# State-space scan: decays in PSUM, input products a step ahead with every fourth on GpSimd, a later sum in 64x64 pieces

## The edit

- The decays are written to PSUM (4 banks). The input products are written to SBUF, in three buffers, and each is made before the scan of the step ahead of it; every fourth (n = 3, 7, 11, 15) is made by GpSimd. The states `h_st` have four buffers.
- The rows of B and C also go to DRAM (`core.bc`) in the stage ahead. A DMA brings each row of C, and the row of B of every fourth step, back spread over 128 partitions. The bf16 rows `m.cs`, their matmul and ScalarE's copy are gone; the bf16 parts of B alone are made.
- TensorE adds up four steps later instead of two. The identity is cut in 64x64 blocks: four matmuls of 64 rows by 64 columns by 512 elements instead of two of 128x128. For the second half the two blocks of 64 channels change places, so that the four matmuls lie in four different quarters of the array.
- `D * x` is a first matmul of each chunk with a diagonal matrix as weights (`skip_w`, made once by ScalarE), on both halves. `finish` is three multiplications of the gate with PSUM, after the fourth step of the next chunk.
- Room for it: `expert_m8` is cut to its used part, and `wfin` is allotted later.

The core of the diff:

```diff
@@ state_space_inputs @@
+                sp.wait_ge(s["xproj_out"], NB)
+                for q in range(2):
+                    sp.dma_start(core.bc[q * NS:(q + 1) * NS, :], xd[64 + 32 * q:64 + 32 * q + NS, :]).then_inc(s["bc_out"], 16)
+                sp.wait_ge(s["bc_out"], 32)
                 sp.wait_ge(s["split"], 3)
                 for q in range(3):
                     sp.dma_start(m.bs[q * NS:(q + 1) * NS, :], parts[q][64:64 + NS, :]).then_inc(s["stacked"], 16)
-                    sp.dma_start(m.cs[q * NS:(q + 1) * NS, :], parts[q][96:96 + NS, :]).then_inc(s["stacked"], 16)
...
+                    if q == 0:
+                        dve.wait_ge(s["bc_out"], 32)
@@ state_space_scan @@
+    EVERY, DEEP, LAG = 4, 4, 4
+    Q = P // 2
+    BY_DVE = NS - NS // EVERY
...
+        inp = [a.rearrange(half, h=HALVES) for a in (room_tm[:, 2, :], room_tm[:, 3, :], third[:, :])]
+        h_st = [a.rearrange(half, h=HALVES) for a in (room_cm[:, 0, :], room_cm[:, 1, :], extra[0][:, :], extra[1][:, :])]
...
+        decay = [core.ps[:, 2 * u * BANK:(2 * u + 2) * BANK].rearrange("p (h b n) -> p h b n", h=HALVES, b=2)
+                 for u in range(2)]
+        b_bc, y_ps = [bank(4), bank(5)], [bank(6), bank(7)]
...
+                def load_c(c, n):
+                    if c is not first or n >= DEEP:
+                        sp.wait_ge(s["hc"], c * NS + n - DEEP + 1)
+                    sp.dma_start(c_row[n % DEEP], core.bc[NS + n, chunk(c)].partition_broadcast(P)).then_inc(c_in[n % DEEP], 16)
...
                 def spread(c, n):
+                    if by_pool(n):
+                        return
+                    d = dve_step(c, n)
+                    if c is not first or n >= 2:
+                        wait_turn(pe, s["input"], d - 1, core.passed)
+                    pe.matmul(b_bc[(n - n // EVERY) % 2], m.pick[:, n, :], m.bs[:, chunk(c)], start=True, stop=True)\
+                        .then_inc(s["b_bc"], 1)
+
+                def quarters(rows, stop):
                     for h in range(HALVES):
+                        for q in range(2):
+                            r, o = q * Q, (q ^ h) * Q
+                            last = pe.matmul(y_ps[h][o:o + Q, :], core.ident[r:r + Q, r:r + Q], rows[r:r + Q, h, :],
+                                             start=False, stop=stop)
+                    return last
+
+                def add_up(c, n, constant):
+
+                    if n == 0:
+                        if not constant:
+                            wait_turn(pe, s["y_read"], c * 3, core.passed)
+                        for h in range(HALVES):
+                            pe.matmul(y_ps[h], skip_w[:, h, :], m.xc[:, h, chunk(c)], start=True, stop=False)
+                    if constant:
+                        pe.wait_ge(s["hc"], c * NS + n + 1)
+                    else:
+                        wait_turn(pe, s["hc"], c * NS + n + 1, core.passed)
+                    quarters(hc[n % 2], n == NS - 1).then_inc(s["summed"], 1)
...
+                with pe.Fori(1, NB) as c:
                     for n in range(NS):
                         spread(c, n)
+                        if n >= LAG:
+                            add_up(c, n - LAG, False)
                         else:
+                            add_up(c - 1, n + NS - LAG, False)
...
@@ VectorE @@
+                def product(c, n):
+                    if by_pool(n):
+                        return
+                    d = dve_step(c, n)
+                    dve.wait_ge(s["b_bc"], d + 1)
+                    if n == 0 and c is not first:
+                        wait_turn(dve, s["h"], c * NS, core.passed)
+                    elif n >= 3:
+                        wait_turn(dve, s["h"], c * NS + n - 2, core.passed)
+                    dve.tensor_tensor(inp[n % 3], m.dtx[:, :, chunk(c)], over(b_bc[(n - n // EVERY) % 2], 1, HALVES), ALU.mult)\
+                        .then_inc(s["input"], 1)
...
+                def steps(c):
+                    product(c, 0)
+                    for n in range(NS):
+                        if n == LAG and c is not first:
+                            finish(c - 1, c * NS)
+                        if n < NS - 1:
+                            product(c, n + 1)
+                        scan(c, n)
+
+                def finish(c, all_summed):
+
+                    dve.wait_ge(s["summed"], all_summed)
+                    g = m.gate[:, 0, chunk(c)]
+                    dve.tensor_tensor(g, g, y_ps[0], ALU.mult).then_inc(s["y_read"], 1)
+                    for q in range(2):
+                        r, o = q * Q, (1 - q) * Q
+                        g = m.gate[r:r + Q, 1, chunk(c)]
+                        dve.tensor_tensor(g, g, y_ps[1][o:o + Q, :], ALU.mult).then_inc(s["y_read"], 1)
@@ GpSimd @@
+                def steps(c):
+                    for n in range(NS):
+                        if n % EVERY == 1:
+                            make_input(c, n + 2)
+                        weigh(c, n)
```

More of the change, by code:

```diff
@@ L731, in _ @@
                 dve.wait_ge(s["xproj_out"], NB)
-                rest = xd[64:P, :]
+                rest = xd[64:64 + NS, :]
                 for q in range(3):
-                    chain(dve.tensor_copy(parts[q][64:P, :], rest))
+                    chain(dve.tensor_copy(parts[q][64:64 + NS, :], rest))
+                    if q == 0:
+                        dve.wait_ge(s["bc_out"], 32)
                     if q < 2:
-                        chain(dve.tensor_tensor(rest, rest, parts[q][64:P, :], ALU.subtract))
+                        chain(dve.tensor_tensor(rest, rest, parts[q][64:64 + NS, :], ALU.subtract))
                 dve.sem_inc(s["split"], 3)
@@ L741, in _ @@
                     if h == 1:
-                        dve.wait_ge(s["stacked"], 96)
+                        dve.wait_ge(s["stacked"], 48)
                     dve.wait_ge(s["dt_v"], (h + 1) * NB)
@@ L754, in state_space_scan @@
 def state_space_scan(nc, core, m):
-    with stage(nc, core, "scan", "b_bc", "c_bc", "c_sb", "cleared", "decay", "input", "h", "hc", "summed", "y_read",
-               "chain") as (s, buf):
+    EVERY, DEEP, LAG = 4, 4, 4
+    Q = P // 2
+    BY_DVE = NS - NS // EVERY
+    with stage(nc, core, "scan", "b_bc", "cleared", "skip", "decay", "input", "input_p", "h", "hc", "summed", "y_read",
+               *(f"c_in{q}" for q in range(DEEP)), "b_in") as (s, buf):
         room_tm = core.xn_tm[:, :, :].rearrange("p j c -> p (j c)").rearrange("p (q n) -> p q n", q=4)
@@ L763, in state_space_scan @@
         half = "p (h n) -> p h n"
-        decay = [room_tm[:, u, :].rearrange("p (h b n) -> p h b n", h=HALVES, b=2) for u in range(2)]
-        h_st = [room_cm[:, u, :].rearrange(half, h=HALVES) for u in range(2)]
+        extra = [buf(f"h{u}", [P, 2 * BANK]) for u in range(2)]
+        third = buf("in2", [P, 2 * BANK])
+        c_row = [room_tm[:, q // 2, q % 2 * BANK:(q % 2 + 1) * BANK] for q in range(DEEP)]
+        inp = [a.rearrange(half, h=HALVES) for a in (room_tm[:, 2, :], room_tm[:, 3, :], third[:, :])]
+        h_st = [a.rearrange(half, h=HALVES) for a in (room_cm[:, 0, :], room_cm[:, 1, :], extra[0][:, :], extra[1][:, :])]
         hc = [room_cm[:, 2 + u, :].rearrange(half, h=HALVES) for u in range(2)]
-        c_sb = [buf(f"c{u}", [P, BANK]) for u in range(2)]
+        b_row = buf("b", [P, BANK])
+        skip_w = buf("skip_w", [P, HALVES, P])
+        c_in = [s[f"c_in{q}"] for q in range(DEEP)]
         def bank(n):
@@ L773, in chunk, with by_pool, dve_step, pool_step @@
             return bass.ds(c * BANK, BANK)
-        b_bc, c_bc, y_ps = [bank(0), bank(1)], [bank(2), bank(3)], [bank(4), bank(5)]
-        inp = core.ps[:, 6 * BANK:8 * BANK].rearrange(half, h=HALVES)
+        decay = [core.ps[:, 2 * u * BANK:(2 * u + 2) * BANK].rearrange("p (h b n) -> p h b n", h=HALVES, b=2)
+                 for u in range(2)]
+        b_bc, y_ps = [bank(4), bank(5)], [bank(6), bank(7)]
+        def by_pool(n):
+            return n % EVERY == EVERY - 1
+        def dve_step(c, n):
+            return c * BY_DVE + n - n // EVERY
+        def pool_step(c, n):
+            return c * (NS // EVERY) + n // EVERY
         with nc.Block(no_gpsimd_drain=True) as block:
@@ L781, in _, with load_b, loads @@
                 zero_last(core, sp)
+                def load_c(c, n):
+                    if c is not first or n >= DEEP:
+                        sp.wait_ge(s["hc"], c * NS + n - DEEP + 1)
+                    sp.dma_start(c_row[n % DEEP], core.bc[NS + n, chunk(c)].partition_broadcast(P)).then_inc(c_in[n % DEEP], 16)
+                def load_b(c, n):
+                    if c is not first or n >= EVERY:
+                        sp.wait_ge(s["input_p"], pool_step(c, n))
+                    sp.dma_start(b_row[:, :], core.bc[n, chunk(c)].partition_broadcast(P)).then_inc(s["b_in"], 16)
+                def loads(c):
+                    for n in range(NS):
+                        if n % EVERY == 0:
```

(102 more changed lines are left out.)

15 lines of the change are left out of this document (7 added, 8 removed).

## What the kernel has to compute

```
h[n, t] = exp(dt[t] * A[n]) * h[n, t-1] + (dt[t] * x[t]) * B[n, t]
y[t]    = sum over n of C[n, t] * h[n, t]  +  D * x[t]
out[t]  = y[t] * silu(z[t])
```

## Where the time went without the edit

| | before |
|---|---|
| time, median of 3 runs | 2189.25 us (2185.25 to 2190.44) |
| the profiled execution: its own time | 2192.07 us |
| the profiled execution: its span | 2190.3 us |
| busy: PE, DVE, ACT, POOL | 66%, 60%, 38%, 40% |
| first and last start of a scan instruction | 702.4 us, 1192.6 us |
| one chunk late in the stage (821 to 882 us), busy of 61 us | PE 41.73, DVE 58.33, ACT 30.80, POOL 36.67 |
| TensorE's granted clock in that chunk | 0.97 of full speed |

### One profiled run, no edit

One profiled execution on the slowest core, in us unless ns is written; L12 is line 12 of the kernel. 1 busy time (PEld: TensorE's weight loads), 2 busy tenths in 40 slices (PEclk: granted clock), 3 DMA queues, 4 the chain that ended last, 5 costly groups with the idle time before them and its releaser, 6 DMA issues. The chain is left out here.

```text
span 2190.3 us, 32978 instructions
## 1 busy us (share of the span) xinstructions
PE 1447.5 (66%) x8520; PEld 1056.0 (48%) x8521; DVE 1319.6 (60%) x2771; ACT 841.6 (38%) x1878; POOL 878.6 (40%) x765
## 2 busy tenths in 40 slices
PE   4489632995283666677666342955379916999993
PEld 2379532994131222222222331944369913899993
DVE  5389850334787999999998780318523376432334
ACT  2189511442255544444443011423223312654441
POOL 1010065553100666666665055532745500561551
PEclk7599755997595999999999655975589955899997
DMA  4600211223001000000000211224122232111224
GB/s 162 269 2 1 87 44 56 69 65 101 9 0 15 1 0 0 0 0 0 0 0 0 76 51 31 62 60 142 50 64 69 56 77 109 34 55 32 70 68 115
DMA packets 108449, 115.02 MB, mean 53 GB/s; under 512 B 17114, under 2 KB 93503, under 8 KB 107760
## 3 DMA queue, kind: packets, MB, share of 16 engines
q1 hardware_dynamic: 90960, 83.49, 12.6%
q0 software_dynamic: 17408, 30.60, 4.3%
HBM read 59.35 MB, written 59.11 MB: 54 GB/s over the span
## 5 line engine op out<-in xcount | busy, mean ns | idle before, releaser
L1759 POOL DMA_INDIRECT results<-ex_y,ex_x x288 | 291.5, 1012 | 323.3 <-DVE ex_y L1721 205.9
L897 POOL TENSOR_TENSOR xn_cm<-xn_cm,scan_c 128x1024 f32<-128x1024 f32 x128 | 301.3, 2354 | 196.3 <-DVE xn_cm L863 196.3
L1752 POOL DMA_INDIRECT slots<-ex_row,ex_idx x256 | 255.4, 997 | 215.1 <-DVE ex_idx L1570 110.8
L801 PE MATMUL ps<-xn_cm,ident 128*128 128x512 f32 x448 | 240.4, 662 | 135.8 <-POOL xn_cm L897 107.8
L1484 ACT ACTIVATE ex_hid<-ps,ex_w_all 128x256 f32<-128x256 f32 x416 | 174.6, 471 | 319.7 <-PE ps L1347 318.8
L863 DVE TENSOR_TENSOR_SCAN xn_cm<-xn_tm,ps 128x1024 f32<-128x1024 f32 x128 | 292.6, 2286 | 5.8 <-ACT xn_tm L835 0.8
L1358 PEld LDWEIGHTS ps<-ex_w_all,ex_hid 128*128 128x128 f32 x2304 | 278.5, 192 | 6.5
L1358 PE MATMUL ps<-ex_w_all,ex_hid 128*128 x2304 | 280.5, 275 | 0.0
L1347 PE MATMUL ps<-ex_xT,ex_w 128*128 128x256 f32 x1152 | 277.2, 384 | 0.7 <-DVE ex_xT L1707 0.7
L1347 PEld LDWEIGHTS ps<-ex_xT,ex_w 128*128 128x128 f32 x1152 | 211.2, 193 | 24.5 <-DVE ex_xT L1707 1.0
L801 PEld LDWEIGHTS ps<-xn_cm,ident 128*128 128x128 f32 x448 | 80.7, 200 | 252.0 <-POOL xn_cm L897 154.9
(11 more groups left out here) (380 smaller groups left out, 1976.8 us busy)
## 6 DMA issues: line engine op xcount, KB each, us to landing
ex_x<-slots SPq DMA_DIRECT2D x152, 129.0 KB, 2.2
slots<-fill SPq DMA_DIRECT2D x18, 924.5 KB, 14.3
ex_row<-results SPq DMA_DIRECT2D x32, 512.0 KB, 7.2
ex_w_all<-in_L_experts SPq DMA_DIRECT2D x24, 578.0 KB, 8.1
results<-ex_y,ex_x POOLq DMA_INDIRECT x288, 2.3
results<-fill SPq DMA_DIRECT2D x4, 1024.0 KB, 26.1
slots<-ex_row,ex_idx POOLq DMA_INDIRECT x256, 2.3
ex_w_all<-in_L_experts SPq DMA_DIRECT2D x8, 512.0 KB, 8.5
```

The costliest lines, as they stand in the source:

```text
L801: last = pe.matmul(y_ps[h], core.ident[:, :], hc[n % 2][:, h, :], start=n == 0, stop=n == NS - 1)
L897: pool.tensor_tensor(hc[u], h_st[u], over(c_sb[u][:, :], 1, HALVES), ALU.mult).then_inc(s["hc"], 1)
L1752: pool.indirect_dma_start(core.slots, bass.IndirectOffsetOnAxis(ap=idx[:, k, j:j + 1], axis=0), row[k][:, j, :], None, bounds_check=ROWS - ...
L1759: pool.indirect_dma_start(core.results, bass.IndirectOffsetOnAxis(ap=xbuf[v][:, t, C:C + 1].bitcast(I32), axis=0), ybuf[v][:, t, :], None, ...
```

## Measured

New time over old: 0.9824, so faster.

| | before | after |
|---|---|---|
| time, median | 2187.25 us (4 runs) | 2148.56 us (2147.95 to 2149.58, 4 runs) |
| ratio to before | | 0.9824, 95% interval 0.9812 to 0.9836 |
| the profiled execution: its own time, its span | 2192.07, 2190.3 us | 2147.99, 2146.2 us |
| busy over the span: PE, DVE, ACT, POOL | 66, 60, 38, 40% | 64, 58, 35, 44% |
| first and last start of a scan | 702.4, 1192.6 us | 707.8, 1150.7 us |

The kernel is 1.8% faster, by 38.7 us. The profiled execution of before took 4.8 us more than the median of the four others, and that of after 0.6 us less than its median, so the two spans differ by more, 44.1 us. From the first scan to the last it is 442.9 us instead of 490.2; the first scan starts 5.4 us later, and behind the last scan the program is 2.2 us shorter.

What follows compares the result with a forecast made beforehand. VectorE was taken to bound the stage. Seven chunks falling from 61 to 57.8 us save 3.3 us each, the first 4 to 5, less 1 to 3 given back: some 26 us, so 2163 us, range 2146 to 2180.

Steps and rivals of the forecast that it cites:

- VectorE's own instructions bound the stage: Stage of the 128 scans: VectorE is the limit, 3.86 us a step; the change takes a quarter of the products off it.
- 1 us of gaps: Between VectorE's instructions: some 1 us a chunk of gaps before, and 1 us again in the sum for after.
- the 54.5 of the prediction: VectorE's chunk after: 16 scans 36.6 us, 12 products 14.7, three gate multiplications 2.2, gaps 1; without the new wait.
- The chunk of before: VectorE's 16 steps in the kernel before: 61 us a chunk, from 128 scans starting over 490 us.
- The new pause behind the finish: TensorE's first sum waits for the finish, with VectorE's next spread of B behind it: 3.3 us, making a chunk 57.8 us.
- the skip pair: TensorE's two skip matmuls behind the finish: 1.9 us, from four full matmuls taking 3.78 us after such a pause.
- GpSimd is below VectorE and can catch up: GpSimd gets 20 instructions of 2.35 us, 47 us a chunk, less than VectorE has.
- No contention from the products: VectorE's products and gate multiplications keep one input in PSUM, so should not suffer beside GpSimd; a product 1.23 us.
- The quarters side by side: TensorE's four quarter matmuls run together; skip pair, quarters and spread then take 3.3 us in all.
- the prediction's way to a slower kernel of 2225 us: Quarters run one behind another, four taking 3.8 us; TensorE needs over 4 us a step; time near 2225 us.
- The stage ahead gives back 1 to 3 us: Ahead of the split, building the skip weights and writing B and C to DRAM cost 1 to 3 us.

## Afterwards

### Why the prediction was right, and where its sum was off

The prediction said faster, 2163 us, within 2146 to 2180; 2148.6 us was measured. The direction was right, and so was the engine that bounds the stage; the saving was 38.7 us instead of 26, near the lower end of the range. The main cause of it is that VectorE does less, and waits less, from one scan to the next: a chunk of 16 steps took 62.2 us before and 57.1 us after. Four numbers of the sum were off by more than 2 us, and they partly cancelled.

- **VectorE's own instructions bound the stage: right, and the main cause.** Two parts of the change shorten what VectorE does from one scan to the next, each worth nearly as much as the whole gain: with GpSimd's quarter of the products given back to VectorE alone the kernel took 2181.3 us (32.8 more), with each product straight ahead of its own scan alone 2181.6 us (33.1 more), and with both undone 2208.5 us, slower than the 2189.7 us of the kernel before in the same comparison. Without these two the rest of the change costs some 19 us.
- **"1 us of gaps" a chunk, before and after: the step that failed.** I took the gaps between VectorE's instructions as something that stays. Before, a scan or a product waited for the one ahead of it, and a step took 3.66 us where the two instructions alone are 3.51. In the change the product is made one step ahead, neither waits for the other, and each starts 0.08 us before the last one's end: 3.31 us, less than the sum of the durations. Four steps, one of them with a product of GpSimd, took 12.1 us. A chunk behind the first is 57.1 us on average, or 51.1 without the pause behind the finish, against the 54.5 of the prediction: 3.4 us, over eight chunks 27 us in favour. The Trainium skill, in "VectorE: DVE Perf Modes", section "The DRAIN you can't avoid", says that the next instruction does not start until the pipe of the one ahead is empty, and that one that is not held starts earlier; the trace agrees with the second part (0.08 us before the end without a wait, 0.03 to 0.20 us behind it with one).
- **The chunk of before: read too short.** The prediction set it at 61 us. From a scan to the same scan of the next chunk it was 62.2 us in the trace: 59.7 us of instructions and 2.5 us of gaps, not 1. The first chunk has no finish and was 59.0 us to the start of the next, where the sum had some 57 (54.5 less 2.2 for the finish, plus the 4 to 5 it was to save). Over the stage that is some 10 us more to save.
- **The new pause behind the finish: right in kind, its size off.** The prediction found the chain (TensorE's first sum waits for the finish, the spread of B stands behind it) and put it at 3.3 us; it was 5.8 in the first pause and 6.0 on average. The term that was mis-sized is the skip pair, 1.9 us in the sum and 3.77 in the trace. The row of before that I read, 3.78 us for "x4", is not four matmuls but two: each fp32 matmul is two entries in the trace, as the counts tell (448 entries for 112 steps of two matmuls, kernel before):

```profile
L801 PE MATMUL ps<-xn_cm,ident 128*128 128x512 f32 x448 | 240.4, 662 | 135.8 <-POOL xn_cm L897 107.8 <-DVEq L875 27.9
```

  The quarters and the spread were close: 1.7 us together, where the sum had 1.4. Seven pauses cost 19 us more than forecast. With the pair left out (the output then lacks D times x) the kernel took 2127.4 us, 21.2 less, and the pause fell to 3.1 us.
- **The pause is not the place of the spread alone.** With TensorE's spreads of B for the next three steps moved ahead of its wait for the finish the kernel took 2143.6 us, 5.0 less instead of the 42 that the pause adds up to. The first sum also frees GpSimd's buffers, and four instructions of 2.35 us later comes the product that the eighth scan needs, 15 us after the finish, whatever VectorE did in between. The prediction said that GpSimd is below VectorE and can catch up. Over a chunk that was so (20 instructions, 47 of 57 us), and in the change it is just so behind the finish as well, with 0.9 us to spare. This chain is one wait behind the one that the profile shows.
- **No contention from the products: right.** They took 1.20 us with GpSimd busy for 48 of 61 us, and the gate multiplications of up to 512 elements 0.66 to 0.70 us, where the one of 1024 elements with two SBUF inputs had taken 2.05 beside GpSimd. The Trainium skill, in "Perfetto Trace Analysis", section "Optimizing Scalar/DVE Operations", warns that VectorE and GpSimd share an SBUF read port, so that moving work between the two might not help. Here it helped by 32.8 us; what stayed on VectorE in the loop has one input in PSUM.
- **The quarters side by side: right.** Eight entries took 1.38 us behind the skip pair, and 1.09 us as the shortest group, where four full ones took 2.81 and 1.98. That quarters run one behind another, the prediction's way to a slower kernel of 2225 us, did not come. With full sums the kernel took 2168.4 us, 19.8 more: 6.2 us of it in VectorE's pauses, and 13.9 in waits for GpSimd's products, which get their turn behind the later sums. The Trainium skill, in "TensorEngine Tiling (Array Packing)", section "Tiling Modes", has a 64x64 mode with four tiles that operate independently; the trace agrees (twice the entries in about half the time).
- **The stage ahead gives back 1 to 3 us: too little.** The first scan started 5.4 us later. VectorE's first subtraction stood 4.20 us for the rows to land in DRAM, since it overwrites what the DMA reads (kernel after, timeline):

```profile
652.76 4.42 DVE L743 TENSOR_TENSOR xn_tm<-xn_tm,ss_dtx 16x4096 f32<-16x4096 f32 x1 [4.20 <-DMA bc<-xn_tm]
```

Together: 26 us forecast, plus 27 for the gaps that became an overlap, plus some 10 for the chunk of before, less 19 for the pause, less some 3 for the stage ahead, is 41 us. The two profiled executions differ by 44.1 us, of which 2.2 lie behind the last scan, which no run explains; the medians differ by 38.7, since the profiled execution of before was a long one. That the time fell inside the range, 2.6 us above its lower end, owes something to luck: 37 us of error one way met 22 the other.

### What to carry to other kernels

Where one engine is the limit, count its time from start to start, not as a sum of durations plus a constant for gaps: two instructions that wait for one another cost 0.17 us more per joint in the kernel before than two that do not in the kernel after (3.66 against 3.31 us for two joints), and 0.29 us more in the loop where the products were put back ahead of their scans. Making the producer one step ahead into another buffer removed that, and was worth as much as taking a quarter of the products off the engine. Take the period that the sum starts from between two starts of the same instruction as well: here it was 62.2 us and not 61. When work is taken off an engine, look for the point of the loop where all engines meet (here the finish), follow every chain that starts there, and price the second-longest too, since mending the first uncovers it. Before pricing a matmul from a row of the trace, check by the counts how many entries one instruction has.

### What the hardware showed that I had not expected

- VectorE starts an instruction 0.08 us before the end of the one ahead when it waits for nothing: 28 joints a chunk make a step shorter than the sum of its instructions.
- A joint with a wait was not the same everywhere: 3.66 us a step before, 3.72 with both parts undone, and 3.72 (first chunk) to 3.89 (in the loop) with single products ahead of their scans beside GpSimd's share. In that last case a scan starts 0.20 us behind its product instead of 0.03. Why stays open.
- TensorE's granted clock was 0.70 of full speed in the stretch where it had been 0.97, with 33.3 us of busy time instead of 41.7. The busy time alone does not give it: with full sums TensorE was busy for 43.1 us there and was granted 0.86. After 10.28 us of idle time the four entries of the skip pair took 3.77 us, 0.94 each, at a granted clock of 0.50 (770 to 774 us), the lower of its two levels (1.2 GHz). With full sums four such entries took 1.98 us at a granted clock of 1.00 (779 to 782 us), once it had been at work for some 7 us. So an engine that is off the critical path can be at its slow level just where it comes back on: by these two durations that was some 1.8 us of a pause. With the skip pair left out the quarters came first behind the idle time and took 1.98 us in place of 1.38, so that leaving the pair out did not save its whole time.
